# Attention and FFN over 8 batches: stacked operands loaded in two parts, heads 0 to 3 first

### What does this kernel compute?

```python
qkv = (x @ qkv_w.T).reshape(b, t, 3, H, HD)            # q, k, v: b, H, t, HD
raw = einsum('bhid,bhjd->bhij', q, k)
scores = sips_alpha[0] * tanh(raw / sips_beta[0])
soft_bits = tanh(x @ hex_w.T)
scores += sigmoid(lambda_logit) * (soft_bits @ soft_bits.T / 2)[:, None]     # "hamming"
hexc = tanh(x @ q6_w.T)
Mh = einsum('ht,tde->hde', softmax(transform_weights / 0.5), transforms)
scores += einsum('bid,hde,bje->bhij', hexc, Mh, hexc) / 6 * 2 * sigmoid(scale_logit)   # "lattice"
attn = softmax(where(causal, scores, -inf))
x = layernorm(x + (attn @ v) @ out_w.T)
xr, xk = mu_r * x + (1 - mu_r) * x_prev, mu_k * x + (1 - mu_k) * x_prev      # x_prev: the token before
x = layernorm(x + sigmoid(xr @ W_r) * (square(relu(xk @ W_k)) @ W_v))
```

### Which lines change?

The load of the stacks of batch n (n from 1 on) is made in two passes: heads 0 to 3 of Q, K and G with all of J, then heads 4 to 15 of Q, K and G. The first pass counts on semaphores of its own (`head_in`), the second on the old ones. TensorE waits for the first before step 0 of a batch and for the second before step 5. A batch has 26 stack transfers in place of 14, with the same bytes.

```diff
--- before.py
+++ after.py
@@ -294,6 +294,7 @@
         STACK_DMAS = [LEVELS, LEVELS, 2, 2 * LEVELS]
         stack_in = [sem(f"stack_in{n}") for n in range(4)]
 
+        head_in = {kind: sem(f"head_stack_in{kind}") for kind in (Q, K, G)}
         first_qk, first_g, second_in = sem("first_qk_in"), sem("first_g_in"), sem("second_in")
 
 
@@ -452,15 +453,21 @@
 
                     sp.wait_ge(raw_ready, PAIRS * (n - 1))
                     stand_alone(sp)
-                for kind in (Q, K, J, G):
-                    if kind == J and not (isinstance(n, int) and n == 1):
-
-                        sp.wait_ge(bias_ready, PAIRS * (n - 1))
-                        stand_alone(sp)
-                    sp.wait_ge(stack_in[kind], 16 * STACK_DMAS[kind] * n)
-                    stand_alone(sp)
-                    sp.wait_ge(scr_in[kind], 16 * SCR_DMAS[kind] * (n + 1))
-                    load_stack(sp, kind, par, stack_in[kind])
+                for heads, kinds in (((0, 4), (Q, K, J, G)), ((4, H), (Q, K, G))):
+                    for kind in kinds:
+                        if kind == J and not (isinstance(n, int) and n == 1):
+
+                            sp.wait_ge(bias_ready, PAIRS * (n - 1))
+                            stand_alone(sp)
+                        whole_kind = kind == J
+                        if heads[0] or whole_kind:
+                            sp.wait_ge(stack_in[kind], 16 * STACK_DMAS[kind] * n)
+                            stand_alone(sp)
+                        elif not (isinstance(n, int) and n == 1):
+                            sp.wait_ge(head_in[kind], 16 * STACK_DMAS[kind] * (n - 1))
+                            stand_alone(sp)
+                        sp.wait_ge(scr_in[kind], 16 * SCR_DMAS[kind] * (n + 1))
+                        load_stack(sp, kind, par, stack_in[kind] if heads[0] or whole_kind else head_in[kind], heads)
 
             def first_stacks():
 
@@ -527,7 +534,10 @@
                     pe.wait_ge(first_qk, 16 * (STACK_DMAS[Q] + STACK_DMAS[K]))
                 elif first and t == PAIRS_PER_QUAD:
                     pe.wait_ge(second_in, 16 * (STACK_DMAS[Q] + STACK_DMAS[K] + STACK_DMAS[G]))
-                elif t == (2 * PAIRS_PER_QUAD if first else 0):
+                elif not first and t == 0:
+                    pe.wait_ge(head_in[Q], 16 * STACK_DMAS[Q] * b)
+                    pe.wait_ge(head_in[K], 16 * STACK_DMAS[K] * b)
+                elif t == (2 * PAIRS_PER_QUAD if first else PAIRS_PER_QUAD):
                     pe.wait_ge(stack_in[Q], 16 * STACK_DMAS[Q] * (b + 1))
                     pe.wait_ge(stack_in[K], 16 * STACK_DMAS[K] * (b + 1))
                 if first and t < PSUM_PAIRS:
@@ -556,7 +566,9 @@
                 if first and t == 0:
                     pe.wait_ge(first_g, 16 * STACK_DMAS[G])
                     pe.wait_ge(s_const_rows, 16 * 4)
-                elif t == (2 * PAIRS_PER_QUAD if first else 0):
+                elif not first and t == 0:
+                    pe.wait_ge(head_in[G], 16 * STACK_DMAS[G] * b)
+                elif t == (2 * PAIRS_PER_QUAD if first else PAIRS_PER_QUAD):
 
                     pe.wait_ge(stack_in[G], 16 * STACK_DMAS[G] * (b + 1))
                 pe.wait_ge(tanh_done, PAIRS * b + t + 1)
```

### What did one profiled run look like?

How to read it: one execution, slowest core, us unless ns; L and a number is a source line. 1 busy time by engine, 2 the same in 40 slices (tenths; PEclk the granted TensorE clock), 3 DMA queues, 4 the chain that set the end, 5 groups by cost and what they waited for, 6 DMA issues and landing times.

```text
span 401.2 us, 9042 instructions
## 1 busy us (share of the span) xinstructions
PE 361.6 (90%) x3045; PEld 209.1 (52%) x3045; DVE 333.0 (83%) x536; ACT 327.9 (82%) x367; POOL 229.8 (57%) x367
## 2 busy tenths in 40 slices
PE   7788878489999999999999999999989998989983
PEld 7473433134665565655564556455634564445572
DVE  4878979348999999989999999999978977797654
ACT  1216899538998999899999999899989998999811
POOL 4516557314578648765777567956684537344542
PEclk9999999859999999999999999999999999999998
DMA  4264786787613576357544763475337630100000
GB/s 127 72 192 144 233 235 177 205 236 174 155 59 116 159 196 176 100 157 189 154 139 128 203 158 116 146 204 159 117 116 209 174 95 2 54 26 3 2 28 26
DMA packets 37809, 53.76 MB, mean 134 GB/s; under 512 B 3523, under 2 KB 35267, under 8 KB 36191
## 3 DMA queue, kind: packets, MB, share of 16 engines
q1 hardware_dynamic: 32909, 50.83, 45.9%
q10 hardware_dynamic: 4865, 2.49, 2.5%
HBM read 38.69 MB, written 14.61 MB: 133 GB/s over the span
## 4 chain that ended last, share of the span: by engine, by line
PE 54%; DVE 12%; ACT 10%; issue 7%; DMA 6%; SPq 6%; POOL 4%; POOLq 0%; DVEq 0%; ACTq 0%
PE raw L521 25%; PE side_bank L521 13%; PE sums L521 12%; DMA i_stack<-hamming_i 5%; ACT probs L829 4%; DVE probs L1073 4%; ACT probs L834 4%; PE side_bank L613 3%; SPq L387 2%; POOL parts L975 2%; POOL res L1003 1%; DVE bn L1158 1%; DMA probs<-in_L_attn_hex_w 1%; SPq L403 1%; ACT k_act L846 1%
## 5 line engine op out<-in xcount | busy, mean ns | idle before, releaser
L1073 DVE SCALAR_TENSOR_TENSOR probs<-probs,scal,raw 128x1024 f32<-128x1024 f32 x160 | 202.3, 1273 | 35.6 <-PE raw L521 35.0
L829 ACT ACTIVATE probs<-raw 128x1024 f32<-128x1024 f32 x160 | 164.4, 1028 | 33.0 <-PE raw L521 30.6
L834 ACT ACTIVATE probs<-probs 128x1024 f32<-128x1024 f32 x160 | 169.8, 1063 | 0.3 <-DVE probs L1073 0.3
L962 POOL TENSOR_SCALAR_AFFINE_SELECT probs<-probs 128x256 f32<-128x256 f32 (+1 forms) x224 | 97.2, 450 | 114.0 <-ACT probs L834 113.6
L521 PE MATMUL raw<-i_stack,j_stack 111*128 111x384 bf16 (+3 forms) x512 | 97.8, 303 | 11.7 <-DMA i_stack<-hamming_i 7.8
L521 PE MATMUL raw<-q_stack,k_stack 72*128 72x384 bf16 (+3 forms) x512 | 97.8, 303 | 9.6 <-DVE probs L1073 7.5
L521 PE MATMUL sums<-probs,values 128*32 128x256 f32 (+2 forms) x1280 | 82.4, 384 | 0.4 <-POOL probs L962 0.4
L521 PEld LDWEIGHTS raw<-q_stack,k_stack 72*128 72x128 bf16 x512 | 42.4, 98 | 58.8 <-DVE probs L1073 27.4
L521 PEld LDWEIGHTS raw<-i_stack,j_stack 111*128 111x128 bf16 x512 | 41.4, 98 | 55.8 <-issue 22.6
L521 PEld LDWEIGHTS sums<-probs,values 128*32 128x32 f32 x1280 | 33.8, 109 | 30.2 <-issue 20.0
L975 POOL TENSOR_TENSOR parts<-whole,parts 128x512 bf16<-128x512 f32 x30 | 35.6, 1195 | 3.8 <-DVE parts L1112 3.1
(11 more groups left out here) (154 smaller groups left out, 347.8 us busy)
## 6 DMA issues: line engine op xcount, KB each, us to landing
q_stack<-q_rows SPq DMA_DIRECT2D x21, 384.0 KB
k_stack<-k_rows SPq DMA_DIRECT2D x21, 384.0 KB
i_stack<-lattice_i SPq DMA_DIRECT2D x21, 288.0 KB
i_stack<-hamming_i SPq DMA_DIRECT2D x21, 288.0 KB
q_rows<-parts SPq DMA_DIRECT2D x8, 384.0 KB, 4.3
k_rows<-parts SPq DMA_DIRECT2D x8, 384.0 KB, 2.6
k_rows<-parts SPq DMA_DIRECT2D x8, 256.0 KB, 2.9
x_res<-in_L_attn_x SPq DMA_DIRECT2D x8, 256.0 KB, 3.0
```

What stands on the lines that cost most here:

```text
L829: nc.scalar.activation(pair_probs(t), raw[:, t % PSUM_PAIRS, :].rearrange("p (u i) -> p u i", u=2), ACT.Tanh).then_inc(tanh_done, 1)
L834: nc.scalar.activation(pair_probs(t), pair_probs(t), ACT.Exp).then_inc(exp_done, 1)
L962: last = nc.gpsimd.affine_select(out=v, in_=v, compare_op=ALU.is_ge, fill=0.0, base=0, pattern=[[0, v.shape[1]], [1, P]], channel_multipli ...
L1073: v.scalar_tensor_tensor(out=o, in0=o, scalar=scal[:, 2:3], in1=raw[:, t % PSUM_PAIRS, :].rearrange("p (u i) -> p u i", u=2), op0=ALU.mult ...
```

### What were the times without the change?

| what | before |
|---|---|
| time, median of 3 (lowest, highest) | 400.71 us (400.51, 401.08) |
| the profiled execution's own time; its span | 402.91 us; 401.2 us |
| TensorE matmuls busy | 361.6 us (90%) |
| VectorE busy | 333.0 us (83%) |
| ScalarE busy | 327.9 us (82%) |
| GpSimd busy | 229.8 us (57%) |
| main DMA queue (q1) | 50.83 MB, 45.9% of 16 engines |
| TensorE's longest wait for a DMA | 7.2 us, for i_stack<-hamming_i |
| mean granted TensorE clock | 0.979 of full speed |

### What happened to the run time?

The edit saved 1.2% of the run time.

| what | before | after |
|---|---|---|
| time, median (lowest, highest) | 400.89 us (400.51, 403.53) | 396.45 us (396.23, 397.58) |
| ratio after / before, 95% interval | | 0.9881 [0.9835, 0.9927] |
| the profiled execution's own time; its span | 402.91; 401.2 us | 396.35; 394.6 us |
| TensorE matmuls busy | 361.6 us | 358.9 us |
| mean granted TensorE clock | 0.979 | 0.992 |

The change takes 4.4 us off the median, 1.2% by the ratio (of the mean times). In a few of the executions behind this document the clock was lower and the time over 1% longer throughout; ratios and medians leave these out.

What follows compares the result with a forecast made beforehand. Before batch 1 the kernel was taken to be bound by its stack loads. From 400.7 us, 11.3 of stall and slow clock go and 3.5 of new VectorE wait comes: 393 us, range 390 to 397.5.

Steps and rivals of the forecast that it cites:

- batch 1's start: Start of batch 1: heads land near 65 us, in time, so bias 0 comes at 75 us instead of after the stall.
- part of the loss was clock: TensorE behind the stall before batch 1: about 4 of the 11.3 us is work at 1.2 GHz.
- the new wait: VectorE's casts for batch 3, at 80.5 us, wait 3 to 4 us for batch 2's q_rows and k_rows; 3.5 in the sum.
- the twelve further issues: SyncE's extra stack issues in each batch, 0.74 us an issue, fit where SyncE waits.
- the loss: TensorE's first period after the fill: 11.3 us lost once, 7.2 stall and about 4 slow clock, all of it going.

### Why was the prediction right, and what was mis-sized?

It forecast a gain of 7.7 us, to 393, in a range of 390 to 397.5, by this sum: a stall of TensorE and the slow clock behind it go (11.3 us), and a new wait of VectorE comes (3.5 us). The measured median went from 400.89 to 396.45 us, a gain of 4.4; on a second chip it was 5.5 (401.06 to 395.56 us). The mechanism held; the gain was forecast too large, and the time came out near the upper end of the range.

**The main cause of the gain** is batch 1's start. TensorE stood idle 7.2 us, until the last i_stack transfer of the whole batch had landed and it could add the biases of the batch's first pair (bias 0) at 81.85 us; with heads 0 to 3 loaded first it starts bias 0 at 74.85 without a wait. TensorE's way from the period's first transposes to its block of 32 sums matmuls fell from 30.7 to 23.7 us, and from that block to the end both kernels take 298.0 us. With the stacks of batch 1 alone in two parts the kernel took 0.9846 of the kernel before's time (395.07 us), and the whole change 0.9881 on one chip and 0.9848 on another: the parts of the later batches give nothing that can be seen.

**Right: part of the loss was clock.** The sum put about 4 us on matmuls at 1.2 GHz behind the stall. In the kernel before, with the stall kept and TensorE filled with matmuls that compute nothing, the clock stayed at 2.4 GHz and the stretch behind the stall shortened from 21.3 to 16.9 us, so 4.4. The Trainium skill, page "TensorE: Matmul & The Clock Gate", section "HAM oscillation — how this bites in real kernels", tells of the same pattern, a wait for a DMA that leaves TensorE idle so that its next work starts at the lower clock; the traces here agree (7.2 us idle, and a granted clock of 0.50 at 80 to 84 us).

**Right: the new wait.** The prediction saw that VectorE's casts for batch 3, which overwrite the one buffer `parts`, would come at about 80.5 us, and that the rows of batch 2, written from that buffer, would have landed only at 85. VectorE came to wait from 80.5 us on, 3.0 us for q_rows and 1.2 for k_rows, until 85.17. The writes stand in SyncE's queue behind the loads of batch 1. Issued ahead of the last loads they had landed by 80.14, but then the last part of G (i_stack) was late instead and TensorE waited 2.1 us. The Trainium skill, page "DMA: Bandwidth & Descriptors", section "Queues, rings and completion order", says that a DMA engine takes a ring's descriptors in order, though a later one may finish its write before an earlier one. Here the rows landed in the order of their issue, q_rows at 83.5 and k_rows at 85.1 us, behind the loads.

**Right: the twelve further issues fit where SyncE waits.** The old last issue had stood for 9.6 us, and in parts no hamming issue took over 1.1 us, so that the next write left at 72.1 instead of 71.3 us. From the sums block of period 1 on, twelve more issues in each batch cost nothing (298.0 us with and without them). In period 1 they were not quite free: the rows landed 0.8 us later.

**Mis-sized: the new wait.** The term was 3.5 us. VectorE waited 4.2 us, of which 0.8 is that later landing, and in the profile the period kept 23.7 - 19.3 = 4.4 us of loss against the period after it: 3.2 us of idle TensorE and the rest, about 1.0 to 1.2, low clock behind it, for the clock fell after this shorter stall too (0.57 at 88 to 92 us; from bias 5 to the sums block TensorE took 9.2 us, and 8.2 where the clock stayed up). The sum counted the wait and not its clock. Another 0.4 us went since TensorE reached the period later (72.87 instead of 72.49 us). With VectorE's casts moved behind the landing, in that period alone, the kernel took 392.65 us and the whole change 395.56 on the same chip (2.9 us, 3.2 by the ratios to the kernel before), and the clock stayed up: that is what the wait ate of the gain.

**Mis-sized most: the loss, read from one execution and taken from a median.** The sum takes the 11.3 us from a profile whose own time was 402.91 us, while the 400.7 it starts from is a median. The two profiles differ by 401.2 - 394.6 = 6.6 us, of the forecast 7.7; the medians by 4.4. The remaining 2.2 us lie between the profiled execution of before and the median. (With four executions of a kernel a difference of medians is itself uncertain: by the intervals of the ratio the gain is 2.9 to 6.6 us on this chip, and 3.1 to 9.1 on the second.) The executions of the kernel before on one chip ran from 399.68 to 403.70 us, those with a mean clock of 0.984 or more at 399.9 to 401.2, those at 0.979 or less at 402.4 to 403.7, and two at 0.980 on either side. The profiled one had 0.979, so its stretch at the low clock was most likely among the longer ones; that was read from times and clocks, and no profile of a 400 us execution exists to show it.

### What carries over to other kernels?

When a stall goes, ask who else would have waited in that time: here the stall had hidden that the write-back of the next batch's rows, in the same queue, lands at the same moment, and about 3 us of the median (4.2 us in the profiles) hung on an engine that had nothing to do with the loads. A time at which everything is pinned shows itself in that it stays (85.1 to 85.3 us in three traces) while work ahead of it moves by 3.7 us. Here moving the consumer behind that time was worth about 3 us, and bringing the transfer forward nothing, as the loads behind it came late instead. And when a loss is read from one profile, compare the profiled execution's own time with the median before subtracting.

### What did the hardware show that was not expected?

- A lower clock earlier can be free: with batch 1 alone in two parts TensorE came to the period 3.7 us later, after stretches at a lower clock, and the kernel finished 1.2 us sooner by the span (393.4 against 394.6 us), as it then had no idle stretch before the pinned landing, and the clock did not fall behind it.
- The last hamming issue of batch 1 in one part held SyncE for 9.6 us; the same bytes in two transfers took at most 1.1 us an issue. Which resource it waited for no trace here shows.
- TensorE's idle stretches of 7.2, 3.2 and 2.1 us all had a stretch at 1.2 GHz behind them, and what it cost did not go by their length: 4.4 us behind the first, about 1.0 behind the second, and about 2.0 behind the third (from bias 5 to the sums block 10.2 us, 9.2 behind the second and 8.2 with the clock up).
